# Five turns of a pipelined kernel written out in place of loops on four engines

## What was changed

Turns 1 to 5 are written out by a Python loop on the four compute engines, so that each engine gets a straight stream of instructions, with constants for semaphore targets and addresses. SyncE's loop stays. `Wo_now`, the copy that fills it and the semaphore `wo_done` are gone; TensorE's output-weight products read `Wo_T` in place. VectorE's chain of waits on its own semaphore counts on through all turns.

```diff
@@ -96,7 +96,6 @@
         WBd_T = sb("WBd_T", [D, N + 1])
         WB_T, Wd_sb = WBd_T[:, 0:N], WBd_T[:, N:N + 1]
         Wo_T = sb("Wo_T", [P, G, D])
-        Wo_now = sb("Wo_now", [P, D])
         bo_rows = sb("bo_rows", [P, BATCH, D])
         cent_T = sb("cent_T", [D, E])
         bB_sb = sb("bB_sb", [P, 1])
@@ -218,7 +217,7 @@
         q_done, chosen_done, num_done = sem("q_done"), sem("chosen_done"), sem("num_done")
         first_ps, rate_read, x_half = sem("first_ps"), sem("rate_read"), sem("x_half")
         xn1_half, h1_half, xn2_half, h2_half = (sem(n) for n in ("xn1_half", "h1_half", "xn2_half", "h2_half"))
-        wo_scaled, bo_ps, bo_done, wo_done = (sem(n) for n in ("wo_scaled", "bo_ps", "bo_done", "wo_done"))
+        wo_scaled, bo_ps, bo_done = (sem(n) for n in ("wo_scaled", "bo_ps", "bo_done"))
 
         def need(eng, s, value):
 
@@ -277,7 +276,7 @@
         PE_AHEAD = dict(norm1=8, project_step=10, project_B=16, spread=19)
         PE_FINISH = 33
         ACT_NEXT = dict(normalise2=11, norm2=12, router=14, hand_over_weights=23)
-        ACT_AHEAD = dict(output_weights=13, normalise1=6, norm1=7, step_size=10, rates=18)
+        ACT_AHEAD = dict(normalise1=6, norm1=7, step_size=10, rates=18)
         ACT_FINISH = 31
         DVE_NEXT = dict(residual1=5, moments2_a=6, moments2_b=7, deviations2_a=9, deviations2_b=9, deviations2_c=9, router_top=15, router_chosen=15, sigmoid_a=18, sigmoid_b=18, sigmoid_over1=18, sigmoid_over2=18, router_sum=21, router_scale=21, hand_over=25)
         DVE_AHEAD = dict(moments1_a=4, moments1_b=4, deviations1_a=4, deviations1_b=4, step_size_a=12, step_size_b=12, step_size_c=13, decay_a=24, decay_b=24, decay_c1=25, decay_c2=25, decay_d1=26, decay_d2=27, state_a=27, state_b1=30, state_b2=32, state_c=33)
@@ -527,7 +526,7 @@
             for j in range(TURN):
                 lo_part(0, j + PARTS)
             turn(0)
-            with pool.Fori(1, G - 2) as g:
+            for g in range(1, G - 2):
                 turn(g)
             turn(G - 2, last=True)
             for j in range(TURN, NC - PARTS - ENDING):
@@ -587,11 +586,6 @@
                 for t in range(TL):
                     nc.scalar.activation(xn2[:, t], x_sb[:, g, t], ACT.Identity, scale=ln2[:, 0, t:t + 1],
                                          bias=ln2[:, 1, t:t + 1]).then_inc(xn2_done, 1)
-
-            def output_weights(g):
-
-                act.wait_ge(y_ps, g)
-                nc.scalar.copy(Wo_now[:].rearrange("p (o d) -> p o d", o=1), Wo_T[:, bass.ds(g, 1)]).then_inc(wo_done, 1)
 
             def norm2(g):
                 act.wait_ge(xn2_ps, g + 1)
@@ -785,8 +779,6 @@
                     step(g, j)
                     if isinstance(g, int) and g == 0 and j == TURN and FIRST * PAIR == EARLY_UP:
                         widen(EARLY_UP)
-                    if not last and j == ahead["output_weights"]:
-                        output_weights(g + 2)
                     if j == following["normalise2"]:
                         normalise2(g + 1)
                     if j == following["norm2"]:
@@ -807,7 +799,7 @@
                         finish(g)
 
             turn(0, ACT_TURN0, ACT_AHEAD0)
-            with act.Fori(1, G - 2) as g:
+            for g in range(1, G - 2):
                 turn(g)
             turn(G - 2, last=True)
             for j in range(TURN, NC - UP):
@@ -820,17 +812,16 @@
 
         @block.vector
         def _(dve):
-            DVE_LINKS = 63
-            chain = {"base": 0, "n": 0}
+            chain = {"n": 0}
 
             def link(ins):
 
                 chain["n"] += 1
                 ins.then_inc(dve_own, 1)
-                dve.wait_ge(dve_own, chain["base"] + chain["n"])
+                dve.wait_ge(dve_own, chain["n"])
 
             def settle():
-                dve.wait_ge(dve_own, chain["base"] + chain["n"])
+                dve.wait_ge(dve_own, chain["n"])
 
             def mark(ins):
 
@@ -840,7 +831,7 @@
 
             def after(n):
 
-                dve.wait_ge(dve_own, chain["base"] + n)
+                dve.wait_ge(dve_own, n)
 
             def beat():
 
@@ -1612,12 +1603,8 @@
                         finish(g)
 
             turn(0, DVE_TURN0, ahead=dict(DVE_AHEAD, moments1_a=None, moments1_b=None, deviations1_a=None, deviations1_b=None))
-            setup_links = chain["n"]
-            with dve.Fori(1, G - 2) as g:
-                chain["base"], chain["n"] = (g - 1) * DVE_LINKS + setup_links, 0
+            for g in range(1, G - 2):
                 turn(g)
-                assert chain["n"] == DVE_LINKS, chain["n"]
-            chain["base"], chain["n"] = (G - 3) * DVE_LINKS + setup_links, 0
             turn(G - 2, last=True)
             for j in range(TURN, NC - WEIGH):
                 weigh(G - 1, j + WEIGH)
@@ -1695,12 +1682,10 @@
 
                 pe.wait_ge(y_done, g + 1)
                 need(pe, out_ready, g)
-                if not isinstance(g, int):
-                    pe.wait_ge(wo_done, g - 1)
                 for u in range(TL // 2):
                     for half in range(2):
                         rows = slice(half * N, (half + 1) * N)
-                        weights = Wo_T[rows, g, :] if isinstance(g, int) else Wo_now[rows, :]
+                        weights = Wo_T[rows, g, :]
                         last = nc.tensor.matmul((Q_ps, T_ps)[half][:, (half * TL // 2 + u) * P:(half * TL // 2 + u + 1) * P],
                                                 y_sb[rows, u * P:(u + 1) * P], weights, start=True, stop=True)
                 last.then_inc(y_ps, 1)
@@ -1961,7 +1946,7 @@
                 if 5 + j <= FIRST * PAIR:
                     spread_first(5 + j)
             turn(0, PE_TURN0, PE_AHEAD0)
-            with pe.Fori(1, G - 2) as g:
+            for g in range(1, G - 2):
                 turn(g)
             turn(G - 2, last=True)
             for j in range(TURN, NC - UP):
```

## The computation

```python
def attn(x, A_log, WB, bB, Wd, bd, Wo, bo):
    A = -softplus(A_log)
    B_t = einsum('bld,nd->bln', x, WB) + bB
    Delta = softplus(einsum('bld,nd->bln', x, Wd) + bd)
    dA = exp(A * Delta)
    dB = (dA - 1.0) / (A + EPS) * B_t
    Ct = concatenate([1, cumprod(dA, axis=1)[:, :-1]], axis=1)
    s = cumsum(dB / (Ct + EPS), axis=1)
    return einsum('bln,dn->bld', Ct * (Ct * s), Wo) + bo

def ffn(xf, centroids, expert_biases, Ws_up, Ws_down, W_up, W_down):
    shared = silu(xf @ Ws_up) @ Ws_down
    aff = xf @ centroids.T
    idx = top_k(aff + expert_biases, 8)
    w = sigmoid(aff[idx]); w = w / (sum(w) + 1e-8)
    cw = zeros((T, 64)).at[arange(T)[:, None], idx].add(w)
    h = silu(einsum('td,edf->etf', xf, W_up))
    y = einsum('etf,efd->etd', h, W_down)
    return shared + einsum('etd,te->td', y, cw)

h = layernorm(x) * (1 + ca) + sa
x = x + ga * attn(h, ...)
h = layernorm(x) * (1 + cb) + sb
x = x + gb * ffn(h, ...)
```

## Baseline

| | before |
|---|---|
| time, median of 3 runs | 449.95 us (449.35 to 450.06) |
| profiled execution | 449.65 us, span 447.8 us |
| TensorE matmul | 438.2 us (98%), 2132 instructions |
| TensorE weight load | 351.5 us (78%), 2132 |
| VectorE | 378.1 us (84%), 1145 |
| ScalarE | 371.9 us (83%), 746 |
| GpSimd | 376.7 us (84%), 308 |
| chain that ended last | TensorE 87% |
| instructions in the profile | 9464 |
| DMA queues of kind "instruction" | 9 packets of 0.15 MB, 16 packets of 0.13 MB |

### One profiled run, no edit

The page is one execution under the profiler, slowest core; times in us unless marked ns, Lnnn a source line. Parts: engine busy times, 40 slices in busy tenths (PEclk is TensorE's granted clock), DMA queues, the critical chain, the costliest instruction groups (busy, mean ns, idle before and its releaser), DMA issues.

```text
span 447.8 us, 9464 instructions
## 1 busy us (share of the span) xinstructions
PE 438.2 (98%) x2132; PEld 351.5 (78%) x2132; DVE 378.1 (84%) x1145; ACT 371.9 (83%) x746; POOL 376.7 (84%) x308
## 2 busy tenths in 40 slices
PE   8898999999999999999999999999999999999997
PEld 6686778877887788877887888877887878888885
DVE  6998887999889988999889988999889976845444
ACT  2758799777997889777987989788987979888884
POOL 2789897988799797988889797988889798879994
PEclk8899999999999999999999999999999999999999
DMA  7890395486754976468653966469762996389840
GB/s 178 181 268 3 91 246 145 108 199 179 209 146 112 229 195 191 105 177 209 188 164 90 247 191 175 128 161 226 182 169 82 241 246 171 102 190 235 229 128 23
DMA packets 45257, 75.45 MB, mean 168 GB/s; under 512 B 14496, under 2 KB 29104, under 8 KB 45232
## 3 DMA queue, kind: packets, MB, share of 16 engines
q1 hardware_dynamic: 42288, 74.37, 64.6%
q10 hardware_dynamic: 2944, 0.80, 0.8%
HBM read 72.00 MB, written 3.15 MB: 168 GB/s over the span
## 4 chain that ended last, share of the span: by engine, by line
PE 87%; SPq 5%; ACT 2%; DVE 2%; DMA 2%; issue 1%; POOL 1%; DVEq 0%; POOLq 0%; ACTq 0%
PE down_ps L1821 13%; PE down_ps L1827 13%; PE down_ps L1822 13%; PE up_ps L1805 12%; PE up_ps L1809 12%; PE up_ps L1806 12%; PE T_ps L1638 2%; DMA stage<-in_L_ffn_W_down 2%; PE Q_ps L1718 2%; SPq L305 1%; PE T_ps L1664 1%; PE Q_ps L1704 1%; SPq L326 1%; SPq L341 1%; PE T_ps L1789 1%
## 5 line engine op out<-in xcount | busy, mean ns | idle before, releaser
L511 POOL TENSOR_TENSOR g_lo<-g_ring,g_hi 128x512 fp32r<-128x512 f32 x254 | 327.2, 1316 | 42.1 <-ACT g_hi L639 40.0
L1124 DVE TENSOR_TENSOR g_ring<-up_ps,cw_b 128x512 f32<-128x512 f32 x248 | 163.1, 683 | 41.5 <-ACT up_ps L627 23.6
L639 ACT CAST g_hi<-g_ring 128x512 fp32r<-128x512 f32 x256 | 157.1, 614 | 21.4 <-PE down_ps L1827 12.0
L627 ACT ACTIVATE up_ps<-up_ps 128x512 f32<-128x512 f32 x248 | 145.1, 585 | 1.7
L1821 PE MATMUL down_ps<-g_hi,down_lo 128*128 128x512 f32 x256 | 105.9, 414 | 0.0
L1827 PE MATMUL down_ps<-g_lo,down_hi 128*128 128x512 f32 x256 | 101.2, 395 | 0.0
L1822 PE MATMUL down_ps<-g_hi,down_hi 128*128 128x512 f32 x256 | 101.1, 395 | 0.0
L1805 PE MATMUL up_ps<-h_hi,up_lo 128*128 128x512 f32 x249 | 98.9, 397 | 0.0
L1809 PE MATMUL up_ps<-h_lo,up_hi 128*128 128x512 f32 x249 | 98.2, 395 | 0.0
L1806 PE MATMUL up_ps<-h_hi,up_hi 128*128 128x512 f32 x249 | 98.1, 394 | 0.0
L1827 PEld LDWEIGHTS down_ps<-g_lo,down_hi 128*128 128x128 f32 x256 | 48.2, 188 | 11.6 <-POOL g_lo L511 0.3
(11 more groups left out here) (347 smaller groups left out, 537.4 us busy)
## 6 DMA issues: line engine op xcount, KB each, us to landing
cw_b<-cw_d SPq DMA_DIRECT2D x246, 256.0 KB, 4.2
stage<-in_L_ffn_W_down SPq DMA_DIRECT2D x4, 512.0 KB, 6.2
x_sb<-in_L_attn_x SPq DMA_DIRECT2D x7, 256.0 KB, 6.0
out<-out_sb SPq DMA_DIRECT2D x7, 256.0 KB, 4.1
stage<-in_L_ffn_W_up SPq DMA_DIRECT2D x6, 256.0 KB, 4.8
cw_d<-cw_T SPq DMA_DIRECT2D x16, 64.0 KB, 2.1
stage<-in_L_ffn_W_up ACTq DMA_DIRECT2D x2, 256.0 KB, 6.6
cw_b<-cw_d SPq DMA_DIRECT2D x4, 128.0 KB, 3.0
```

The costliest lines, as they stand in the source:

```text
L511: nc.gpsimd.tensor_tensor(g_lo[:, half_slot(ch)], g_ring[:, place_of(ch)], g_hi[:, half_slot(ch)].bitcast(fp32), ALU.subtract).then_inc(lo ...
L627: nc.scalar.activation(up_ps[slot(ch)][:], up_ps[slot(ch)][:], ACT.Silu).then_inc(s_done, 1)
L639: nc.scalar.copy(g_hi[:, half_slot(ch)], g_ring[:, place_of(ch)]).then_inc(hi_done, 1)
L1124: nc.vector.tensor_tensor(g_ring[:, place_of(ch)], up_ps[slot(ch)][:], cw_b[:, q % SLOTS, place * GT:(place + 1) * GT], ALU.mult).then_inc ...
```

## Measured

About level: a run takes 0.28% less time than it did.

| | before | after |
|---|---|---|
| time, median of 10 runs | 449.91 us (449.10 to 450.54) | 448.56 us (448.29 to 449.39) |
| ratio | | 0.9972, 95% interval 0.9963 to 0.9982 |
| profiled execution's span | 447.8 us | 446.9 us |
| instructions in the profile | 9464 | 8039 |

The changed kernel is 1.35 us faster. A second measurement of the same two kernels gave 0.9986, with an interval of 0.9974 to 0.9998 (449.27 against 450.15 us): faster both times, by 0.14 to 0.28%. In the later measurements the executions whose mean granted clock lay outside 0.990 to 0.993 took 0.3 to 1.4 us longer than the others of the same kernel (in one measurement of the kernel before, 15 had a median of 450.34 us and the other 20 one of 449.56), and the kernels have different shares of them.

The account below looks back on a forecast made before the run. The prediction took TensorE to bound the kernel wherever the change acts. From 449.95 us it took 0.4 us of TensorE's waiting for VectorE, all else counting nothing, to reach about 449.6 us, between 448.4 and 450.9 us.

Parts of the forecast that it names:

- TensorE is the bound, and the others have slack: In a one-turn stretch TensorE is busy all 46.00 us; VectorE, ScalarE and GpSimd have 4 to 6 us of slack.
- The loop's branch costs TensorE nothing: At the loop's end TensorE's starts are 0.23 us apart, against 0.24 us in written-out chunks, so removing the branch gains nothing.
- Reading the output weights in place gives nothing: Output-weight products wait 1.8 us in five loop turns, 0.4 us in the written-out turn reading in place; no gain for TensorE.
- the copy that is saved lies in slack: Removing ScalarE's copy of the output weights was claimed to gain nothing, as it lies in slack.
- Longer code might stall TensorE: Bringing in five turns' more code while DMA is busy: one 0.36 us stall a turn, 1.8 us, giving 451.8 us.
- the way to slower: Strongest case for slower, from bringing in longer code: 451.8 us; slower by over 0.2% had a chance of 0.17.
- The sum: Whole kernel: 449.95 us less 0.4 us of TensorE's up-projection waits for VectorE, about 449.6 us, called no change.
- quicker register waits on VectorE: VectorE's many register waits might get quicker, returning 0.4 us of the 1.4 us TensorE's up-projections wait for VectorE.

## Afterwards

### Why the prediction was right in its frame, too small in its sum and wrong in its reason

**The main cause.** The change is 1.35 us faster (448.56 against 449.91 us, ratio 0.9972) mainly because fewer scans on VectorE collide with a product on GpSimd. In each of turns 0 to 5 (a turn is one group's pass through its chunks) VectorE runs one scan of 128x255, `Ct<-dA`, at nearly the moment when GpSimd starts a 128x512 product. If GpSimd starts first, be it by 0.03 us, the scan takes 1.41 to 1.81 us (a lost race); if the scan starts first, be it by 0.01 us, it takes 0.68 or 0.69 us. The kernel before loses this three times in its profiled execution, the changed kernel once. Each loss makes VectorE 0.7 to 1.1 us late, it has 0.13 us of idle time to make that up in the 4 us that follow, and TensorE then gives up about 0.37 us at the turn's end. In the ten traces of this case the stretch of TensorE's products there, from the last up-projection product ahead of the transposes of `fT` to the second one behind them, takes 1.74 to 1.78 us after all 15 lost races; of the 45 other turns 38 take 1.36 to 1.38 us, and in six of the remaining seven VectorE had waited 0.5 us or more for a DMA. Two losses fewer are 0.73 us of the 0.95 us by which the two traces part. The runs bear it out. With the scan merely placed ahead of one weighting in the kernel before, all loops, register operations and the copy kept, no race is lost and the time is 448.99 us, ratio 0.9975 (0.9965 to 0.9985); on the same chip the kernel before takes 450.15 us and the changed kernel 449.27 us. With two tiny products put ahead of the scan in the changed kernel all six races are lost and it takes 451.54 us, and 450.46 us with the same products and GpSimd held back until the scan is done, though the hold costs TensorE about 0.3 us a turn itself.

The Trainium skill says this of the two engines on its page "SBUF — State Buffer", section "Who interferes with whom": a VectorE instruction with two SBUF inputs contends with a GpSimd instruction that reads SBUF, and "Issue order, not op shape, decides who blocks." The traces agree: the scan reads `dA` and `zeros` from SBUF and takes 0.68 or up to 1.81 us by order alone, and in turns 3 to 5 of the kernel before, GpSimd's product behind a winning scan takes 1.74 to 1.76 us in place of 1.30 us.

**TensorE is the bound, and the others have slack.** Right as an average: TensorE is busy for 46.00 of 46.00 us in a mid-turn stretch before and after. Too coarse for VectorE: its 4 us of slack per 46 us isn't at the turn's end, where a lateness of 1.1 us reaches TensorE.

**The loop's branch costs TensorE nothing.** Right: its products start 0.23 us apart across the branch, and 0.23 us apart at the same place in the written-out stream.

**Reading the output weights in place gives nothing, and the copy that is saved lies in slack.** The first half was right: the idle time before the output-weight products is 2.2 us in six turns before and after. The second isn't settled: the changed kernel with the copy put back has a ratio of 0.9989 (0.9977 to 1.0002) to the kernel before, against 0.9972 and 0.9986 without it, and with the copy the scan of turn 0 comes 0.2 us later against TensorE. But the copy isn't what decides the races of turns 1 to 5: with it put back all five are still won, by 0.04 to 0.12 us.

**Longer code might stall TensorE (the way to slower).** It didn't: the instruction queues moved 0.28 + 0.20 MB in place of 0.15 + 0.13 MB, and from 88 us on no step between two of TensorE's products grew by over 0.035 us.

**The sum: 0.4 us back out of TensorE's 1.4 us of waiting for VectorE.** This is the step that failed. The term was the right one, TensorE's wait for VectorE's weighted chunks: it fell from 1.4 to 0.4 us in the traces, by 1.0 us and not by 0.4. The traces part by 0.95 us and the medians by 1.35 us, so a gain of 0.28% was called no change, and faster by over 0.2% had a chance of 0.31; the time stayed inside the range of 448.4 to 450.9 us, 0.16 us from its lower end. Two things were missed. The wait is only part of the delay, since late inputs also show in the steps before the transposes and behind the up-projection, 0.36 or 0.37 us a turn in three parts. And its origin stood in the trace: one instruction of one shape with durations from 0.68 to 1.81 us. The reason given, quicker register waits on VectorE, was wrong, so that the right term was named is in part luck: with VectorE alone written out the kernel took 450.85 us, 1.0019 (1.0005 to 1.0032) of before, and lost two races; with TensorE and ScalarE alone written out it took 449.17 us, 0.9983 (0.9972 to 0.9993), and lost one.

**What stays open.** Why the scan comes earlier with TensorE and ScalarE written out and the copy gone isn't isolated. The traces show which side moves: in every kernel without the hold GpSimd's product starts 0.68 or 0.69 us after TensorE's last up-projection product ahead of the scan, and the scan of turns 1 to 5 starts 0.65 to 0.78 us after it in the kernel before and 0.56 to 0.60 us after it in the two traces of the changed kernel. The shares of the two engines and of the copy weren't tried apart, and the changed kernel wasn't run with the scan moved ahead as well, which would show what the loops cost without any race. The 0.22 us of the traces outside the two steps, and the 0.4 us between the traces' and the medians' difference, are not assigned; one profiled execution can't tell how often each race is lost in others. Why VectorE alone written out came out slower than before is open too.

### What to carry to other kernels

Before a loop is written out to save its overhead, look in the trace for one instruction whose duration differs between turns: here the scan's 0.68 and 1.8 us held more than the loop's branches and registers. A mean by group hides it (1.19 us over the six scans before, 0.86 us after). A longer duration alone is no cost, though: VectorE's other scan, `s_sum<-dB`, takes 0.69 us in turns 0 to 2 of the kernel before and 1.06 to 1.09 us in turns 3 to 5, and it is the first three whose ends come late. What counts is whether the late result is awaited, and that is read from TensorE's starts. If such a pair of instructions on VectorE and GpSimd meets within a tenth of a microsecond, try first to fix the order by program order on the engine that would lose, and not by a wait: here the swap gave 0.25%, and the wait on GpSimd only moved the stall (TensorE waited 1.7 us for its held product). And an engine that is idle for 9% of the time on average, as VectorE here, can still be critical at one point of each turn.

### What the runs showed of the hardware

In these traces whoever starts second gives way for most of the other's instruction. In all 15 lost races the scan ends 1.84 or 1.85 us after the start of GpSimd's product, though it starts between 0.03 and 0.43 us behind it: it takes the longer, the earlier it comes. In the won races of the changed kernel it is the product that ends 1.77 us after the scan's start, and takes 1.64 to 1.67 us in place of 1.30.

Register operations of the loops were many and nearly free here: the profile has 1425 instructions fewer after the change, and 500 integer operations of VectorE's sequencer alone are gone, yet TensorE's rate is the same, and the kernel that keeps them all and has only the scan moved is no slower than the changed one (448.99 against 449.27 us on the same chip).

The first combine weights of each next group land by DMA at varying moments, and VectorE waited for them. In the kernel with GpSimd held back, turn 1:

```profile
148.03 1.29 DVE L1130 TENSOR_TENSOR g_ring<-up_ps,cw_b 128x512 f32<-128x512 f32 x2 [1.08 <-DMA cw_b<-cw_d]
```

A wait of 1.00 to 1.14 us there delayed TensorE at the same place as a lost race does, in the traces of three of the kernels (GpSimd held back, held back with the late scan, copy put back); waits of 0.57 and 0.62 us in the changed kernel had no such effect. In between, one of 0.81 us in the kernel with the scan moved cost TensorE 0.08 us, and one of 0.54 us with a second of 0.42 us behind it, in the second trace of the changed kernel, 0.13 us. So VectorE's margin at the turn's end is some 0.6 to 0.8 us by these traces, and this landing is a second source of the spread between runs of one kernel, by the traces alone: no run changed it.
